# The opening of a twelve-layer decoder: another order of the first loads, and two jobs moved from the opening into the first layer

## The diff under test

The block `load_constants` gives way to a class `Opening` with semaphores that live as long as the program. The block ahead of L0a now has SyncE alone, which issues the first batch's rows of x, two constants, L0a's weights, the other rows of x, and then the remaining constants. The steps of L0a wait for what they read. "absorb" stands later in the list, behind the layer norm of batch 0. The four fills run on GpSimd at step "x" of batches 2 to 5 of L0a. VectorE rounds `causal_min` in "absorb"; GpSimd rounds the other six constants at step "x" of batch 6.

```diff
-    if latent:
-        order.append(("absorb", 0, 0))
     for u in range(-2 * U, B * U + 2 * U + 1):
...
+        if latent and u == -U:
+            order.append(("absorb", 0, 0))
         put("scores", b, part)
...
-                    if kind == "x" and b == 2 and stacks is not None:
+                    if kind == "x" and b == 2 and stacks is not None and opening is None:
                         fill_stacks(pool, stacks, filled)
+                    if kind == "x" and 2 <= b < 6 and opening is not None:
+                        name_of, par = ("k", "q")[(b - 2) // 2], b % 2
+                        pool.memset(stacks[name_of][:, par].rearrange("p h k -> p (h k)").bitcast(F32),
+                                    ONE_PAIR if name_of == "k" else 0.0).then_inc(opening.stacks_filled, 1)
+                    if kind == "x" and b == 6 and opening is not None:
+                        opening.round_others(pool)
...
                     if kind == "absorb":
 
+                        opening.round_causal(dve)
                         dve.wait_ge(absorbed, 2)
...
                     if kind == "ln":
 
+                        if opening is not None and b == 0:
+                            dve.wait_ge(opening.first_rows, 48)
+                        if opening is not None and b == 1:
+                            dve.wait_ge(opening.other_rows, 16)
...
-def load_constants(nc, const, x_sb, x, const_in, follow, stacks):
...
+class Opening:
...
+    def load(self, sp, x_sb, x, const_in, follow):
+        first = x.rearrange("b (t p) d -> p (b t) d", p=P)
+        sp.dma_start(x_sb[:, 0:QT, :], first[:, 0:QT, :]).then_inc(self.first_rows, 16)
+        for n in ("ident", "minus_half"):
+            sp.dma_start(self.const[n][:], const_in[n]).then_inc(self.first_rows, 16)
+        follow.load(sp)
+        sp.dma_start(x_sb[:, QT:NT, :], first[:, QT:NT, :]).then_inc(self.other_rows, 16)
+        sp.dma_start(self.wide["causal_min"][:], const_in["causal_min"]).then_inc(self.causal_in, 16)
+        for n, a in const_in.items():
+            if n not in ("ident", "minus_half", "causal_min"):
+                self.others += 1
+                sp.dma_start(self.wide[n][:] if n in self.wide else self.const[n][:], a).then_inc(self.others_in, 16)
+
+    def round_causal(self, dve):
+        dve.wait_ge(self.causal_in, 16)
+        dve.tensor_copy(self.const["causal_min"][:], self.wide["causal_min"][:]).then_inc(self.causal_ready, 1)
+        dve.wait_ge(self.causal_ready, 1)
+
+    def round_others(self, pool):
+        pool.wait_ge(self.others_in, 16 * self.others)
+        for n in BF16_CONSTS:
+            if n != "causal_min":
+                pool.tensor_copy(self.const[n][:], self.wide[n][:]).then_inc(self.others_ready, 1)
...
-        load_constants(nc, const, x_sb, x, const_in, follow.get("constants"), stacks["L0x"])
+        wide = {n: room.enter_context(nc.sbuf_tensor("wide_" + n, list(const_in[n].shape), F32)) for n in BF16_CONSTS}
+        opening = Opening(nc, ctx, wide, const)
+        with nc.Block() as block:
+
+            @block.sync
+            def _(sp):
+                opening.load(sp, x_sb, x, const_in, follow["constants"])
```

More of the change, by code:

```diff
@@ L697, in attention_cross, with attention_rows @@
         sem.clear()
-def attention_rows(nc, x_sb, const, w, cfg, ahead, follow, stacks):
+def attention_rows(nc, x_sb, const, w, cfg, ahead, follow, stacks, opening):
     C, kd = cfg["chunks"], cfg["kd"]
@@ L3430, in attention_fidelity_layer, with __init__ @@
         fidelity_tail(nc, x_sb, y_all, const, tail, name + "tail_")
-def load_constants(nc, const, x_sb, x, const_in, follow, stacks):
[L3435 to L3459, removed]
+class Opening:
+    def __init__(self, nc, ctx, wide, const):
+        names = ("first_rows", "other_rows", "causal_in", "others_in", "causal_ready", "others_ready", "stacks_filled")
+        (self.first_rows, self.other_rows, self.causal_in, self.others_in, self.causal_ready, self.others_ready,
+         self.stacks_filled) = (ctx.enter_context(nc.semaphore("opening_" + n)) for n in names)
+        self.wide, self.const, self.others = wide, const, 0
+    def load(self, sp, x_sb, x, const_in, follow):
[19 more added lines that the diff above has]
+                pool.tensor_copy(self.const[n][:], self.wide[n][:]).then_inc(self.others_ready, 1)
@@ L3506, in decoder @@
                 attention_rows(nc, x_sb, const, layers[name], dict(ROWS[name], name=name + "_"), ahead[name], follow.get(name),
-                               stacks.get("L3x") if name == "L3a" else None)
+                               stacks["L3x"] if name == "L3a" else stacks["L0x"] if name == "L0a" else None,
+                               opening if name == "L0a" else None)
             else:
```

## The computation

```python
x = x + _L0_attn_ref(_layernorm(x, axis=-1), L0_attn_wq, L0_attn_wk_down, L0_attn_wv_down,
                     L0_attn_wk_up, L0_attn_wv_up, L0_attn_wo)      # L0a: causal, 8 heads, latent keys and values of 32
x = x + _L0_xattn_ref(_layernorm(x, axis=-1), ctx_1024, L0_xattn_w_q, ...)   # L0x: 16 heads of 8, 512 keys
x = x + _L0_ffn_ref(_layernorm(x, axis=-1), L0_ffn_gate_w, L0_ffn_w1, L0_ffn_w2)
...
```

## Where the time went without the edit

| | before |
|---|---|
| median of 3 runs | 2680.62 us (2675.12 to 2686.98) |
| span of the profiled execution | 2693.3 us |
| TensorE matmul busy | 2274.5 us, 84% |
| VectorE busy | 1567.7 us, 58% |
| ScalarE busy | 1336.8 us, 50% |
| GpSimd busy | 714.3 us, 27% |

### Profiler output for the unedited kernel

The page is one execution under the profiler, slowest core; times in us unless marked ns, Lnnn a source line. Parts: engine busy times, 40 slices in busy tenths (PEclk is TensorE's granted clock), DMA queues, the critical chain, the costliest instruction groups (busy, mean ns, idle before and its releaser), DMA issues. The chain is left out here.

```text
span 2693.3 us, 48335 instructions
## 1 busy us (share of the span) xinstructions
PE 2274.5 (84%) x16465; PEld 1476.8 (55%) x16465; DVE 1567.7 (58%) x4625; ACT 1336.8 (50%) x3615; POOL 714.3 (27%) x981
## 2 busy tenths in 40 slices
PE   6969997789898499953859999867968999799999
PEld 4635543755555155531747676556846776366653
DVE  4757772246666687734256674543457775777730
ACT  3726661136554276645436776322335565366642
POOL 2122212444443323100723331233412111322100
PEclk9979998879998699976979999978979999799989
DMA  2023326120000233230610000253410000433200
GB/s 74 2 79 96 100 52 195 41 63 32 33 17 17 55 107 89 76 100 0 125 44 1 1 1 1 95 131 108 139 53 1 2 2 2 111 84 84 63 18 16
DMA packets 126656, 155.77 MB, mean 58 GB/s; under 512 B 22592, under 2 KB 89289, under 8 KB 125266
## 3 DMA queue, kind: packets, MB, share of 16 engines
q1 hardware_dynamic: 113858, 141.30, 18.3%
q0 software_dynamic: 8640, 8.31, 1.5%
q10 hardware_dynamic: 3920, 3.09, 0.6%
HBM read 117.83 MB, written 35.51 MB: 57 GB/s over the span
## 5 line engine op out<-in xcount | busy, mean ns | idle before, releaser
L584 ACT ACTIVATE L3x_p_ring<-L3x_ps_t 128x512 f32<-128x512 f32 x256 | 141.7, 598 | 105.8 <-PE L3x_ps_t L663 104.7
L467 DVE CUSTOM_DVE_ANT_0 L3x_ps_s<-L3x_ps_s,L3x_mask_q 128x512 f32<-128x512 f32 x256 | 170.0, 717 | 35.0 <-PE L3x_ps_s L642 33.6
L584 ACT ACTIVATE L1x_p_ring<-L1x_ps_t 128x512 f32<-128x512 f32 x256 | 137.5, 621 | 76.3 <-PE L1x_ps_t L661 76.3
L584 ACT ACTIVATE L0x_p_ring<-L0x_ps_t 128x512 f32<-128x512 f32 x256 | 137.5, 623 | 73.1 <-PE L0x_ps_t L661 73.1
L470 DVE TENSOR_REDUCE L0x_mx<-L0x_ps_s 128x2 f32<-128x1024 f32 x128 | 151.8, 1221 | 34.3 <-PE L0x_ps_s L642 33.8
L470 DVE TENSOR_REDUCE L1x_mx<-L1x_ps_s 128x2 f32<-128x1024 f32 x128 | 151.9, 1221 | 28.4 <-PE L1x_ps_s L642 27.1
L1006 ACT ACTIVATE L2a_probs<-L2a_ps_s,L2a_top 128x256 f32<-128x256 f32 x256 | 118.0, 473 | 78.4 <-DVE L2a_top L956 78.4
L661 PE MATMUL L3x_ps_t<-L3x_q_stack,L3x_k_stack 128*128 128x256 bf16 x512 | 120.9, 275 | 5.3 <-DMA L3x_q_stack<-L3x_m_rows 5.0
L1006 ACT ACTIVATE L3a_probs<-L3a_ps_s,L3a_top 128x128 f32<-128x128 f32 (+1 forms) x256 | 104.2, 423 | 38.2 <-DVE L3a_top L952 36.1
L663 PE MATMUL L3x_ps_t<-L3x_mask_k,const_ident_bf 128*128 128x256 bf16 x512 | 120.5, 275 | 0.0
L890 POOL COPY L3a_wide<-L3a_inverse 128x128 f32<-128x128 f32 x128 | 33.8, 293 | 226.6 <-DVE L3a_inverse L969 226.6
(11 more groups left out here) (717 smaller groups left out, 6112.1 us busy)
## 6 DMA issues: line engine op xcount, KB each, us to landing
L2f_w_e<-L2f_in_w_e SPq DMA_DIRECT2D x23, 544.0 KB
L0x_k_stack<-L0x_k_dram SPq DMA_DIRECT2D x96, 96.0 KB
L1x_k_stack<-L1x_k_dram SPq DMA_DIRECT2D x96, 96.0 KB
L3x_k_stack<-L3x_k_dram SPq DMA_DIRECT2D x96, 96.0 KB
L0f_w<-L0f_in_w SPq DMA_DIRECT2D x32, 256.0 KB, 4.6
L1a_rk_wide<-L1a_rk_dram SPq DMA_DIRECT2D x8, 1024.0 KB
L1f_w<-L1f_in_w SPq DMA_DIRECT2D x32, 256.0 KB
kept_x<-ctxT SPq DMA_DIRECT2D x24, 256.0 KB, 3.5
```

Source lines behind the costliest of these rows:

```text
L467: last = dve.tensor_tensor_reduce(span, span, mask_q[:, t, :], 1.0, 2 * MASKED, ALU.add, ALU.max, accum_out=mx[:, t, k:k + 1])
L584: act.activation(p_ring[:, u % RING, j * BANK:(j + 1) * BANK], t_bank(o), ACT.Exp, scale=scale).then_inc(out["t"].sem, 1)
```

## Timing with the edit

Change in run time: -0.35%.

| | before | after |
|---|---|---|
| median, first comparison (6 runs each) | 2682.14 us | 2672.8 us (2670.59 to 2673.58) |
| ratio, first comparison | | 0.9965 (95%: 0.9953 to 0.9976) |
| ratio, second comparison (9 runs of after) | | 0.9977 (0.9967 to 0.9988) |
| span of the profiled execution | 2693.3 us | 2671.4 us |
| TensorE matmul busy | 2274.5 us | 2269.9 us |

A forecast was written before the change was run, and what follows sets the result against it. The prediction took the first 25 us to be bound by a serial chain with no engine near full. A shorter opening (2.1 us) and the layer norm beside "absorb" give about 4.6 us together: 2680.62 to 2676 us, range 2669 to 2682.

The forecast's parts named there:

- the same two pieces: In the first 25 us: shorter opening block, 2.1 us, and layer norm of batch 0 beside "absorb", 2.45 to about 0.1.
- the last step: Behind the opening: all that follows is a serial sequence of layers, so the gain of about 4.6 us reaches the end.
- The opening block ends with the last issue: Opening: block ends with SyncE's last issue, about 14.35 in place of 16.48 us; 2.1 us, up to 0.4 more.
- The layer norm beside absorb: L0a's head: layer norm runs during "absorb", so 2.45 us before the first transposition shrink to about 0.1.
- The moved fills and roundings are free: L0a: 3.48 us fills fit GpSimd's 3.96 us gaps; roundings, at most 6.5 us, overrun but are wanted a slot later.
- The route to 2693 us: L0a: fills and roundings delay VectorE or softmax reciprocals; if all lands on the chain, 17 us less 4.6, about 2693 us.
- The reading of the gap: L0a: GpSimd idles 3.96 us ahead of the layer-norm step where each 3.48 us fill is put.
- such slack for the roundings alone: L0a: the six roundings, at most 6.5 us, overrun the gap, but the results they delay are wanted a slot later.
- The gain reaches the end, and nothing else changes: Behind the opening: layers run as a serial sequence, so the gain of about 4.6 us was expected to reach the end.

## Looking back

### Why the prediction was right in its mechanism, and small in its sum

The main cause of the measured gain is the shorter opening: the first transposition of normalised rows moved from 25.11 to 20.73 us, and the next layer, L0x, started 4.56 us earlier in the first traces of before and after. The prediction had 4.6 us from the same two pieces. In a second pair of traces the transposition moved from 25.45 to 21.77 us, but L0x started only 1.70 us earlier, for the reason under the last step.

- **The opening block ends with the last issue (predicted 2.1 us, up to 0.4 more).** L0a's first matmul moved from 17.54 to 15.51 us, 2.03 us. The route was a little off. The last issue was expected to end near 14.35 us and ended at 15.06: the issue behind the large load of x took 2.88 us where others take 0.43 (1.56 in the old opening). The way from the block's end to the first matmul, 0.45 us in place of 1.06, made up for it, and the weights had landed, as forecast.
- **The layer norm beside absorb, the product of L0a's weights (predicted about 2.4 us).** The gap between the copy behind absorb and the first transposition fell from 2.45 to 0.06 us. With this as the one change to the kernel before, the transposition came 2.27 us earlier; with this alone taken out of the kernel after, it came 2.72 us later.
- **The moved fills and roundings are free.** Right in the outcome: each fill took 3.5 or 1.8 us and the roundings together 3.3 us (the estimate was at most 6.5). L0a, from its first transposition to L0x, took 126.0 us before and 125.8 after. The route to 2693 us, all of it landing on the chain, did not occur. The reading of the gap was wrong for the first fill. GpSimd's idle stretch ahead of that layer-norm step was 2.91 us before, not 3.96, and the fill of 3.5 us overran it: VectorE's step beside it took 0.82 us in place of 0.17. That L0a took no longer for it was luck: the prediction had argued such slack for the roundings alone.
- **The gain reaches the end, and nothing else changes.** This is the term that was mis-sized. The kernel gained 9.3 us in the first comparison (6.4 to 12.6 by its interval) and 6.2 us by the ratio of the second (3.2 to 8.8), against 4.6 forecast. The step took each stage as a fixed time to which the opening's gain is added, and L0a is not fixed: TensorE goes to its faster clock earlier or later. The unchanged kernel after showed both, with the rise at 38.31 and at 44.65 us, and the late case costs 2 us. In these traces that took from the gain, as both of the old kernel had the early case. What adds to the gain is small: 0.37 us lies outside the span, where a time exceeds its span by some 1.8 us with the new opening and some 2.2 with the old one. It is 2.2 again with a second, nearly empty block behind the new opening. The prediction gave up to 0.4 us to the block that is gone, but inside the chain.

The 21.9 us between the two profiled spans are another matter. In the layer L2f the profiled execution of before stood still without a cause in the trace and took 185.7 us; another execution of the same kernel took 171.5. The first of these is the profile that the prediction read. Its span of 2693.3 us lay 6 us above the highest of the three times, 2686.98 us, and should have been read as a warning. It is none of the timed runs, so it does not explain the medians.

The rest of the excess goes with the clock. The first six runs of after had a mean granted clock of 0.9285, the 59 runs of before with a recorded clock, one at 0.74 aside, 0.927. At 0.926 and at 0.929, the two values with the most runs of after, the medians of before and after are 5.3 us apart (14 and 5 runs) and 5.0 us (7 and 4). That is near the 4.9 us that the 4.56 us of the first pair of traces and the piece outside the span give. This is a sorting of runs afterwards and not an experiment, so the cause of the excess is argued and not shown.

What stays open is whether any of it is lasting. Behind L0x's start the three traces at a granted clock of 0.926 took 2525.0 us with the old opening and 2524.9 and 2525.2 with the new one, which speaks against a lasting gain there. Nothing points to the place of the instructions in their streams: with the new opening padded so that all later work of TensorE, ScalarE and VectorE stood where it did before, the ratio was 0.9981 and L2f took 170.4 us. What held three engines still in that one execution isn't known.

### What to carry to other kernels

When a block begins with all loads and ends with a barrier, order the loads by first use, let each engine wait for its own, and move what only a later layer needs into gaps of an idle engine: the shortening of the chain can be read off the rows, and whether it reaches the next layer has to be seen in more than one execution (4.56 us in one pair of traces here, 1.70 in the other). Put work that waits for nothing, here a product of weights, beside a latency chain such as the layer norm. Before the gain is read off one pair of traces, compare the profiled span with the timed runs and cut both traces at a common instruction: here 4.56 of the 21.9 us between the spans lay ahead of L0x.

### What the runs showed of the hardware that was not expected

TensorE's faster clock comes at different steps in different executions of one program. The same eight score matmuls took 1.65 us in one execution of after, at 39.68 us, and 0.92 in the other, at 38.51; TensorE had been working since 16.54 and 15.51 us, and the first clock records, of full speed, begin at 44.65 and 38.31 us. The two durations are read as its levels of 1.2 and 2.4 GHz. The Trainium skill (TensorE: Matmul & The Clock Gate, Part 1: The HAM clock gate) says that the monitor behind this clock is not restarted by the start of a kernel, so that the moment of the change varies, by about half a microsecond either way. The two executions agree that it varies, but they lie 6.3 us apart. A gain of 2 us ahead of that moment can be lost again: the two kernels that had only one part of the change started L0x at 150.74 and 151.29 us, no more than 0.4 earlier than before. Whether an earlier start makes the late case more frequent is not shown by seven traces.

SyncE's issue of a load takes 0.43 us as a rule, but the one right behind the load of x's rows took 2.88, 3.11, 3.13 and 4.18 us in four traces with the new opening, and 1.56, 1.58 and 1.99 in three with the old, where one load brings all of x. With the new opening this sets when L0a begins: 15.51 us with 2.88, and 16.54 in the execution with 3.13, where the next issue took 1.21 as well.

A fill on GpSimd can hold a small step of VectorE. A 128x2 step that takes 0.17 us for the other batches took 0.82 or 0.83 us beside the first fill, in all four traces with the fills in L0a, and ended within 0.03 us of the fill's end. The other steps of VectorE beside the fills kept their times. Why this one is held is not shown.
